# Warming products from a constant at the start, and none between the projections, in a kernel of two attention and two expert layers

## The diff under test

The warming products read a constant of ones in place of a tile that VectorE clears, and no longer wait for it; eight of them stand at the begin instead of six. The one between the projections is gone; two follow the queries' projection, and of the two that stood on either side of the first fill the one behind it is kept. On VectorE the low part of the keys comes before the cast of the first selector. The clears of `neg_max` and `ident_pad` move from GpSimd to VectorE, which does them before the input has landed, and GpSimd waits for the one of `neg_max`.

```diff
-WARM_START, WARM_PROJ, WARM_EARLY = 6, (1, 1, 1, 2), {2: 1}
+WARM_START, WARM_PROJ, WARM_EARLY = 8, (2, 1, 2), {2: 1}
...
         def _(pool):
...
-            link(pool.memset(neg_max[:, :, :, :].bitcast(F32), 0.0))
-            pool.memset(ident_pad[:, :].bitcast(F32), 0.0).then_inc(ident_cleared, 1)
+            pool.wait_ge(max_cleared, 1)
             pool.wait_ge(LD["proj"], 16)
...
         def _(dve):
...
+            dve.memset(neg_max[:, :, :, :].bitcast(F32), 0.0).then_inc(max_cleared, 1)
+            dve.memset(ident_pad[:, :].bitcast(F32), 0.0).then_inc(ident_cleared, 1)
             dve.wait_ge(LD["x"], 16)
             moments(0, x)
             by_deviation(0)
             dve.tensor_scalar(h[:, :], x[:, :], mv[:, 0:1], rstd[:, 0:1], ALU.subtract, ALU.mult).then_inc(N[0]["normed"], 1)
-            dve.wait_ge(LD["mem"], 16)
+            dve.wait_ge(LD["proj"], 16)
+            low_part(0, "k", AT_BK)
             dve.wait_ge(LD["sel"], 16)
-            dve.wait_ge(sel_cleared_V, 1)
             to, of = rows_of_selector(0)
             dve.tensor_copy(to, of).then_inc(sel_by_V, 1)
-            dve.wait_ge(LD["proj"], 16)
-            low_part(0, "k", AT_BK)
             low_part(1, "q", AT_BQ)
...
         def _(pe):
+            ones = nc.const_aps.tensor(1.0, [P, UNITS], BF16)
+
             def stay_warm(n, bank=7):
                 for _ in range(n):
-                    pe.matmul(ps[bank][:, :], zeros[:, 0:P], zeros[:, :], start=True, stop=True)
+                    pe.matmul(ps[bank][:, :], ones[:, 0:P], ones[:, :], start=True, stop=True)
...
-            pe.wait_ge(zeroed, 1)
             stay_warm(WARM_START)
             pe.wait_ge(LD["mem"], 16)
             pe.wait_ge(LD["proj"], 16)
             pe.matmul(ps_proj("k"), proj[:, AT_WK:AT_WK + P], mem[:, :], start=True, stop=True).then_inc(A["proj"], 1)
-            stay_warm(WARM_PROJ[0])
             pe.wait_ge(N[0]["normed"], 1)
             pe.matmul(ps_proj("q"), proj[:, AT_WQ:AT_WQ + P], h[:, :], start=True, stop=True).then_inc(A["proj"], 1)
+            stay_warm(WARM_PROJ[0], 3)
             pe.wait_ge(A["mask_lhs"], 1)
             pe.wait_ge(mask_ready, 1)
+            fill(0)
             stay_warm(WARM_PROJ[1], 3)
-            fill(0)
-            stay_warm(WARM_PROJ[2], 3)
             fill(1)
             fill(2)
-            stay_warm(WARM_PROJ[3], 3)
+            stay_warm(WARM_PROJ[2], 3)
```

More of the change, by code:

```diff
@@ L240, in program @@
         mask_cleared = sem("mask_cleared")
-        zeroed, consts, ident_cleared, ident_ready, mask_ready, sel_cleared_V, sel_cleared_A, sel_by_A, sel_by_V, routers_split = (
-            sem(n) for n in ("zeroed", "consts", "ident_cleared", "ident_ready", "mask_ready", "sel_cleared_V", "sel_cleared_A", "sel_by_A", "sel_by_V", "routers_split"))
+        zeroed, consts, max_cleared, ident_cleared, ident_ready, mask_ready, sel_cleared_V, sel_cleared_A, sel_by_A, sel_by_V, routers_split = (
+            sem(n) for n in ("zeroed", "consts", "max_cleared", "ident_cleared", "ident_ready", "mask_ready", "sel_cleared_V", "sel_cleared_A", "sel_by_A", "sel_by_V", "routers_split"))
         names = ("proj", "high", "low", "mask_lhs", "ones", "filled", "stacked", "v_done", "v_ready", "cleared", "blocks_A", "blocks_V", "blocks_P", "s1", "max", "q2_built", "q2_ready", "s2", "exp", "pv", "half_copied", "centre", "deviation", "gathered", "read", "read_turned")
@@ L253, in program @@
         F = {n: sem("f_" + n) for n in names}
-        N_CONST = 4 + QUADS + 1
+        N_CONST = 3 + QUADS + 1
         block = ctx.enter_context(nc.Block())
```

## The program it belongs to

```python
q = jnp.einsum('oc,bct->bot', Wq, target) + bq[None, :, None]
k = jnp.einsum('oc,bcs->bos', Wk, source) + bk[None, :, None]
...
dot = jnp.einsum('bhdt,bhds->bhts', q, k) / math.sqrt(HEAD_DIM)
mask = target_mask[:, :, :, None] * source_mask[:, :, None, :]
dot = mask * dot - (1.0 - mask) * NEG
amap = jax.nn.softmax(dot, axis=-1) * mask
out = jnp.einsum('bhts,bhds->bhdt', amap, v)
...
x = x + _L0_xattn_ref(_layernorm(x, axis=-1), ctx_2048, mask_Bx1x2048_fk1, mask_Bx1x2048_fk1, ...)
x = x + _L0_ffn_ref(_layernorm(x, axis=-1), ...)
x = x + _L1_xattn_ref(_layernorm(x, axis=-1), ctx_2048, mask_BxS2_bk0)
x = x + _L1_ffn_ref(_layernorm(x, axis=-1), ...)
```

## Where the time went without the edit

| | before |
|---|---|
| median of 2 executions | 106.81 us (106.36 to 107.25) |
| profiled execution, device time | 106.08 us |
| its span, slowest core (core 6) | 104.3 us (cores 103.7 to 104.3) |
| PE busy | 98.5 us, 94% |
| DVE busy | 80.9 us, 78% |
| ACT busy | 71.3 us, 68% |
| POOL busy | 47.7 us, 46% |
| PE share of the chain that ended last | 87% |

### Profiler output for the unedited kernel

The page is one execution under the profiler, slowest core; times in us unless marked ns, Lnnn a source line. Parts: engine busy times, 40 slices in busy tenths (PEclk is TensorE's granted clock), DMA queues, the critical chain, the costliest instruction groups (busy, mean ns, idle before and its releaser), DMA issues.

```text
span 104.3 us, 1800 instructions; the slowest of 8 cores (103.7 to 104.3 us)
## 1 busy us (share of the span) xinstructions
PE 98.5 (94%) x546; PEld 75.2 (72%) x546; DVE 80.9 (78%) x212; ACT 71.3 (68%) x143; POOL 47.7 (46%) x61
## 2 busy tenths in 40 slices
PE   5999999999989999999999999979999999999990
PEld 2356776566758868688888888637888888897980
DVE  4359999777975699999494949864779999995951
ACT  5569696979751699986758484962199999655410
POOL 7783888999149004964041322320000999600000
PEclk9999999999999999999999999999999999999999
DMA  2799999999999981089899999999960000000001
GB/s 59 159 298 278 325 318 299 358 347 341 289 295 311 297 322 46 0 269 269 222 316 261 299 319 322 338 327 311 338 240 2 0 0 0 6 0 0 0 0 50
DMA packets 6778, 21.46 MB, mean 206 GB/s; under 512 B 881, under 2 KB 1778, under 8 KB 6770
## 3 DMA queue, kind: packets, MB, share of 16 engines
q1 hardware_dynamic: 6626, 21.23, 65.4%
q10 hardware_dynamic: 144, 0.13, 0.4%
HBM read 21.23 MB, written 0.13 MB: 205 GB/s over the span
## 4 chain that ended last, share of the span: by engine, by line
PE 87%; ACT 3%; DMA 3%; issue 2%; POOL 2%; DVE 1%; SPq 0%; POOLq 0%
PE ps L1036 35%; PE ps L1059 15%; PE ps L1076 5%; PE ps L1048 5%; PE ps L893 5%; PE ps L925 4%; PE ps L880 4%; DMA mem<-in_mem 3%; POOL k_bd L421 2%; PE ps L945 1%; PE ps L838 1%; PE ps L937 1%; PE ps L907 1%; PE ps L1101 1%; ACT k_bd L500 1%
## 5 line engine op out<-in xcount | busy, mean ns | idle before, releaser
L348 POOL TENSOR_TENSOR w_lo<-raw,w_hi 128x512 fp32r<-128x512 f32 x19 | 33.2, 1767 | 38.5 <-ACT w_hi L445 38.5
L445 ACT ACTIVATE w_hi<-raw 128x512 fp32r<-128x512 f32 x48 | 27.4, 627 | 0.0
L348 DVE TENSOR_TENSOR w_lo<-raw,w_hi 128x512 fp32r<-128x512 f32 x33 | 25.5, 819 | 0.1
L1036 PE MATMUL ps<-w_hi,hT_hi 128*128 128x512 f32 (+2 forms) x52 | 22.1, 426 | 0.0
L1036 PE MATMUL ps<-w_lo,hT_hi 128*128 128x512 f32 (+2 forms) x52 | 20.5, 393 | 0.0
L746 DVE SCALAR_TENSOR_TENSOR arena<-arena,rout,ps 128x96 f32<-128x96 f32 (+10 forms) x59 | 15.2, 323 | 5.9 <-ACT arena L542 5.8
L1059 PE MATMUL ps<-w_down,unitT 128*128 128x256 f32 (+1 forms) x72 | 17.1, 381 | 0.0
L1036 PE MATMUL ps<-w_hi,hT_lo 128*128 128x512 f32 (+2 forms) x52 | 16.2, 392 | 0.0
L1059 PEld LDWEIGHTS ps<-w_down,unitT 128*128 128x128 f32 (+1 forms) x72 | 13.0, 190 | 1.7 <-issue 0.3
L542 ACT ACTIVATE arena<-ps,rstd 128x512 f32<-128x512 f32 (+1 forms) x13 | 8.7, 685 | 7.9 <-PE ps L1036 7.9
L624 DVE TENSOR_REDUCE neg_max<-ps 128x2 fp32r<-128x512 f32 x16 | 10.6, 689 | 2.2 <-PE ps L880 2.1
(11 more groups left out here) (166 smaller groups left out, 138.4 us busy)
## 6 DMA issues: line engine op xcount, KB each, us to landing
raw<-in_weights SPq DMA_DIRECT2D x26, 512.0 KB, 8.5
w_down<-in_weights SPq DMA_DIRECT2D x13, 512.0 KB, 8.3
late<-in_late SPq DMA_DIRECT2D x1, 224.0 KB, 4.2
proj<-in_proj ACTq DMA_DIRECT2D x1, 131.0 KB, 2.9
x<-in_x SPq DMA_DIRECT2D x1, 128.0 KB, 2.7
mem<-in_mem SPq DMA_DIRECT2D x1, 128.0 KB, 2.8
out_x<-x SPq DMA_DIRECT2D x1, 128.0 KB, 1.8
gather<-in_gather SPq DMA_DIRECT2D x1, 72.0 KB, 11.4
```

The source lines that it names most:

```text
L348: eng.tensor_tensor(piece("lo", j, p), piece("raw", j, p), piece("hi", j, p).bitcast(F32), ALU.subtract).then_inc(lo_done[who], 1)
L445: high = Splitter(act, "A", lambda o, i: act.activation(o, i, ACT.Copy))
L1036: m = pe.matmul(o, rows_part[:, k, :], weights_part[:, slot, b, k * UNITS:k * UNITS + n], start=(i == 0), stop=(i == len(steps) - 1))
```

## Forecast, written ahead of the run

Bound in the first 7 us by the chain from input landing through both projections to the first filled banks; terms sum to about -0.2 us, set between 106.08 and 106.81 us, giving 106.4 us, range 105.8 to 107.1 us.

## Measured

The edit hardly moved the run time (-0.47%).

The changed kernel takes 106.33 us (median of 34 executions, lowest 105.95) beside 107.1 us (median of 33, lowest 106.13) of the kernel before. The ratio is 0.9953 with a 95% interval from 0.9932 to 0.9975, so the kernel is faster by 0.5 us (0.27 to 0.73 us of 107.1 us).

The account below looks back on a forecast made before the run.

Parts of the forecast that it names:

- The time, 106.4 us, and the chance for a difference within 2%: Whole kernel: 106.4 us predicted, with chance 0.95 of within 2%, 0.03 of faster and 0.02 of slower by over 2%.
- An earlier, unbroken start brings the full pace forward by 0.2 us on the late cores, and the slowest core sets the time: Beginning, TensorE: its clock rises at another moment on each core; an earlier, unbroken start brings this forward some 0.2 us.
- The product between the projections is gone, so the query projection starts 0.1 us earlier: Between the projections: without the 0.43 us warming product, the query projection starts about 0.1 us earlier.
- the second product ahead of the first fill costs up to 0.2 us: Ahead of the first fill: the second warming product costs up to 0.2 us where it runs at the low clock.
- The low part of the keys before the cast, 0.1 us: VectorE before the first fill: keys' low part no longer behind the 0.41 us cast; fill needs both, perhaps 0.1 us.
- The key projection starts 0.3 us later: Beginning, TensorE: eight products from about 0.9 us end near 4.3 us, so the key projection starts 0.3 us later.
- The clears taken from GpSimd fill no wait, and they fit on VectorE before its input lands: Before GpSimd's first blocks: it was idle 1.60 us, so moved clears fill no wait; they fit on VectorE before its input.
- The way to a slower kernel, 107.3 us, by eight products that hold up the key projection: Key projection held up 0.4 us, first fill another 0.3 us at the low clock, no earlier rise: 107.3 us.

## Review

### Why the prediction was right in its outcome and wrong in its sum

The main cause of the measured 0.5 us is that cores on which TensorE stays at the 1.2 GHz level until about 8 us or later have become rare. Before the change TensorE worked from 1.20 to 3.94 us and then idled until the memory input landed. On a core where it idled for 0.80 us, in a trace of the kernel before, a warming product still took 0.65 us at 8.10 us; on a core that idled 0.36 us one took 0.38 us at 6.18 us. The spans were 105.3 and 104.1 us. In the traces of all kernels nine cores kept the low level in this way, all with a gap of 0.53 us or more ahead of the key projection and a span of 105.0 us or more; none of 66 cores with a shorter gap did, and five with as long a gap had reached the 2.4 GHz level before it. Cores with a span over 104.7 us, called late here, were 49 of 264 before (46 of them of 105.0 us or more) and 7 of 272 after (5), and at least one of eight was late in 28 of 33 executions before and in 6 of 34 after. An execution took 107.2 us with one and 106.2 us without, in both kernels. Not every late core is of this kind: one of 104.8 us had waited 0.87 us for a mask row that landed late, at the full pace. With the beginning alone changed (eight products from the constant, from 0.78 us), the kernel took 106.31 us beside 107.1 us, a ratio of 0.9935 (0.9898 to 0.9971), and 2 of 88 cores were late: the whole gain. That a long gap ahead of the rise goes with a late rise is seen in all of these traces; why it does, no run shows.

The Trainium skill, page "TensorE: Matmul & The Clock Gate", section "Part 1: The HAM clock gate", says that "the default state is throttled, and activity releases the throttle", and that the moment of release isn't tied to the kernel's start and so varies. The traces agree: with the same instructions, the key projection took 1.22 us on one core and 0.70 us on another of one execution, and cores got to the full pace at moments that in the traces lie between less than 4 us and more than 9 us. The spread is wider than the half a microsecond either way that this page of the Trainium skill gives: with warming products from 0.78 us on and no gap in them, one core of the changed kernel got there before 4 us (its eight products took 3.19 us, those of the others 3.57 us) and another of the same execution only after 6 us (its query projection still took 1.22 us from 5.03 us).

Point by point:

- *The time, 106.4 us, and the chance for a difference within 2%.* The median was 106.33 us. It met the number by luck, because two errors met: the prediction reckoned from between 106.08 and 106.81 us, while the kernel before has a median of 107.1 us over more executions, and it took off 0.2 us, while the change gives 0.5 us.
- *An earlier, unbroken start brings the full pace forward by 0.2 us on the late cores, and the slowest core sets the time.* The right mechanism, and the term that was mis-sized. The only trace at that time had no late core, so the term was read as a small shift. What the beginning changes is how often a core misses its chance to reach the full pace, and a miss costs 1.0 us of the execution (0.88 us by the pace alone on the core of 105.3 us). Changed alone, the beginning gave 0.7 us (0.3 to 1.1 us).
- *The product between the projections is gone, so the query projection starts 0.1 us earlier; the second product ahead of the first fill costs up to 0.2 us.* The start was seen: the query projection begins at 5.29 us, as its own input is ready, instead of 5.42 on the slowest traced cores. The time shows neither the gain nor the cost: with the warming products around the projections moved alone, the kernel took 107.14 us beside 107.1 us, ratio 1.0016 (0.9983 to 1.0048).
- *The low part of the keys before the cast, 0.1 us.* Neither shown nor excluded: VectorE's part alone gave 0.9987 (0.995 to 1.0025). In the executions without a late core the whole change and the kernel before were equal to 0.1 us (106.28 and 106.23 us), so little can be left of it.
- *The key projection starts 0.3 us later.* Seen: 4.25 us instead of 3.98 us on the slowest traced cores, since the eighth product ends only then.
- *The clears taken from GpSimd fill no wait, and they fit on VectorE before its input lands.* Seen: GpSimd idled 2.69 us instead of 1.60 us ahead of the same copy, which began at 9.75 instead of 9.74 us, and VectorE had done both clears by 3.17 us and idled until its input came at 3.67 us.
- *The way to a slower kernel, 107.3 us, by eight products that hold up the key projection.* It didn't come. But both parts of the beginning were needed for a gain in time. With the earlier begin and six products only, TensorE idled 0.80 to 1.06 us and 22 of 44 cores were late against 9 of 44. With seven products that begin at 1.20 us and end about when the input lands, spans of 105.0 us or more were 4 of 128 against 31 of 260, but executions without a late core were slower by 0.2 us, and the ratio was 0.9991 (0.995 to 1.0032), no shown gain.

What stays open: how much of the gain is due to the earlier begin and how much to the closed gap. Together they give it; the later end alone makes the slow spans rarer but is not shown to shorten the time, and the earlier begin alone makes more cores late. Eight products that wait until 1.20 us were not tried, nor the constant and the cleared tile with all else alike, so that the number of products and what they read aren't told apart from the two ends.

### What to carry to other kernels

When a kernel's times fall into two groups, look at the spans of all cores over many executions before reading one trace: the first trace here was of the rarer kind (5 of 33 executions), and what cost most in the median wasn't in it. Where TensorE's first real work waits for an input, let the warming products start with the first instruction and last until the input has landed even on a slow core; a start without a wait did harm where a gap opened at the other end (22 of 44 cores late against 9 of 44). On eight cores a mishap of 19% per core is in most executions (28 of 33 here), so that making it rare is worth more than shortening the path by a tenth of a microsecond.

### What the runs showed of the hardware that was not expected

- The level of TensorE's clock at the begin isn't in the row of the granted clock. On a late core of the kernel before it read 1.00 from 4 to 8 us while 512 columns took 0.43 us, nearly twice the 0.24 us of later. The Trainium skill warns on the page "TensorE: Matmul & The Clock Gate", section "Seeing it yourself", that the clock's events in a trace have been seen to be unreliable; the trace agrees in so far as durations had to be taken instead.
- The landing of the same 128 KB input, issued at the same moment, let the key projection begin between 3.77 and 5.25 us on the cores of one execution of the kernel with the moved products.
- The share of late cores of the unchanged kernel was 49 of 264 on one chip, and on another 14 of 152 in one set of executions and 14 of 64 in a second set. It scatters that much on one chip, so a comparison of this kind needs many executions of both kernels side by side, and a difference between the chips is not shown.
